# Multiplying the new rows of a graph network with both weight matrices before the aggregation instead of after it

### What is the reference?

```python
# layer 1
h = maximum(layernorm(x), 0)
cos = beta * (h @ h.T) / (norm2 @ norm2.T + 1e-07)
x = x + softmax(cos + (1 - adj) * -1e9, axis=1) @ h
# layer 2
h = maximum(layernorm(x), 0)
deg = clip(sum(adj, axis=1), 1)
x = x + h @ W_self + ((adj @ h) / deg) @ W_neigh
```

### What does the change do?

W_self and W_neigh are loaded and split ahead of the adjacency. For each group of 512 rows TensorE transposes h2 (fp32) and multiplies it with both matrices side by side, in two halves of two tiles; ScalarE and VectorE write h2 @ W_neigh as high and low halves into the table, and VectorE adds h2 @ W_self to the rows x. For steps 0 to 4 this is done among the pairs of the attention, in banks of the scores' ring; for steps 5 to 7 among the first chunks of the aggregation. What the aggregation yields is scaled by the degree and added to x by VectorE. The old transposes, copies and products behind the aggregation go, and so does GpSimd's low half. GpSimd's scales come one pair earlier.

```diff
+    EARLY = NS - 3
     RING = [("unit", 0), ("unit", 1), ("score", 0, 0), ("score", 0, 1), ("score", 1, 0), ("score", 1, 1), ("unit", 2)]
     for k in range(2, NP):
         RING += [("score", k, 0), ("score", k, 1)]
         if k % 2 == 0 and 3 <= k // 2 + 1 < NS:
             RING += [("unit", k // 2 + 1)]
+        for g in range(EARLY):
+            at = k - 2 - (FIRST[g + 1] + 8)
+            if at == 0:
+                RING += [("h2", g)]
+            if at in (1, 2):
+                RING += [("product", g, at - 1)]
+    RING += [("product", EARLY - 1, 1)]
...
+        def agg_bank(g, t):
+
+            return t // 2 * 4 + g % 2 * 2 + t % 2
+
+        def counts(g, t):
+
+            return ps[:, agg_bank(g, t):agg_bank(g, t) + 2, 2 * D]
+
+        def late_bank(i):
+
+            return 6 + i % 2
+
+        def h2_bank(s):
+
+            return 5 + AT["h2", s] % 3 if s < EARLY else late_bank(3 * (s - EARLY))
+
+        def product_bank(s, i):
+
+            return 5 + AT["product", s, i] % 3 if s < EARLY else late_bank(3 * (s - EARLY) + 1 + i)
+
+        def products_of(s, i, which):
+
+            return ps[:, product_bank(s, i), :].rearrange("p (t w d) -> p t w d", t=2, w=2)[:, :, which, :]
...
+            sp.dma_start(w_in[:, 0:D], w_neigh_in).then_inc(s_w, 16)
+            sp.dma_start(w_in[:, D:2 * D], w_self_in).then_inc(s_w, 16)
...
-                    if k == FIRST[done + 1] + 4:
+                    if k == FIRST[done + 1] + 3:
                         scales_of_x2(done)
-                    if k == FIRST[done + 1] + 8:
-                        second_low(done)
-            second_low(5)
...
-            second_low(6)
-            second_low(7)
...
+            def h2_high(s):
+
+                act.wait_ge(s_h2_t, s + 1)
+                act.activation(unit_hi(s * TPS, TPS), ps[:, h2_bank(s), :], ACT.Copy).then_inc(s_h2_hi, 1)
+
+            def second_high(s, i):
+
+                a = s * TPS + 2 * i
+                act.wait_ge(s_prod, 2 * s + i + 1)
+                act.activation(tab_v[:, a:a + 2, D:2 * D], products_of(s, i, 0), ACT.Copy, scale=TS / (HS * WS)).then_inc(s_hh2, 1)
...
+                    for s in range(EARLY):
+                        at = k - (FIRST[s + 1] + 6)
+                        if at == 0:
                             second_h(s, 0, 2)
-                        if k == FIRST[s + 1] + 7:
+                        if at == 1:
                             second_h(s, 2, TPS)
-                            second_high(s)
+                        if at == 4:
+                            h2_high(s)
+                        if at == 5:
+                            second_high(s, 0)
+                        if at == 6:
+                            second_high(s, 1)
...
+            second_high(EARLY - 1, 1)
+            second_h(5)
+            h2_high(5)
+            second_h(6)
+            second_high(5, 0)
+            second_high(5, 1)
+            h2_high(6)
+            second_high(6, 0)
+            second_high(6, 1)
+            second_h(7)
+            h2_high(7)
+            second_high(7, 0)
+            second_high(7, 1)
...
+            def split_weights():
+
+                dve.wait_ge(s_w, 32)
+                then(dve.tensor_scalar(w_hi, w_in, WS, None, ALU.mult))
+                dve.scalar_tensor_tensor(w_lo, w_in, WS, w_hi, ALU.mult, ALU.subtract).then_inc(s_wsplit, 1)
+
+            def h2_low(s):
+
+                dve.wait_ge(s_h2_hi, s + 1)
+                dve.tensor_tensor(unit_lo(s * TPS, TPS), ps[:, h2_bank(s), :], unit_hi(s * TPS, TPS), ALU.subtract
+                                  ).then_inc(s_h2_lo, 1)
+
+            def second_rows(s, i):
+
+                a = s * TPS + 2 * i
+                rows = x_v3[:, a:a + 2, 0:D]
+                dve.wait_ge(s_hh2, 2 * s + i + 1)
+                dve.scalar_tensor_tensor(rows, products_of(s, i, 1), 1.0 / (HS * WS), rows, ALU.mult, ALU.add).then_inc(s_own, 1)
+                dve.scalar_tensor_tensor(tab_v[:, a:a + 2, 0:D], products_of(s, i, 0), TS / (HS * WS),
+                                         tab_v[:, a:a + 2, D:2 * D], ALU.mult, ALU.subtract).then_inc(s_tab2, 1)
...
+                    if k == 4:
+                        split_weights()
+                    for g in range(EARLY):
+                        after = k - (FIRST[g + 1] + 8)
+                        if after == 0:
+                            h2_low(g)
+                        if after in (1, 2):
+                            second_rows(g, after - 1)
...
+            for s in range(EARLY, NS):
+                h2_low(s)
+                second_rows(s, 0)
+                second_rows(s, 1)
+
+            def add_aggregate(g, t, part):
+
+                dve.wait_ge(s_own, 2 * (g + 1))
+                row = x_row(g * TPS + t)
+                cols = slice(part * D, (part + 1) * D)
+                return dve.scalar_tensor_tensor(row, ps[:, agg_bank(g, t), cols], rden[:, t:t + 1], row, ALU.mult, ALU.add)
...
             g = NS - 1
             for t in range(TPS):
-                own, low = slice(t * D, (t + 1) * D), slice(ROWS + t * D, ROWS + (t + 1) * D)
-                bank = agg_bank(g) + t
                 dve.wait_ge(s_agg, g + t + 1)
-                then(dve.tensor_scalar(den_s[:, t:t + 1], ps[:, bank, 2 * D:TW], 1.0, None, ALU.max))
+                then(dve.tensor_scalar(den_s[:, t:t + 1], ps[:, agg_bank(g, t), 2 * D:TW], 1.0, TS, ALU.max, ALU.mult))
                 then(dve.reciprocal(rden[:, t:t + 1], den_s[:, t:t + 1]))
-                then(dve.tensor_scalar(neigh[:, own], ps[:, bank, 0:D], rden[:, t:t + 1], None, ALU.mult))
-                then(dve.scalar_tensor_tensor(neigh[:, own], ps[:, bank, D:2 * D], rden[:, t:t + 1], neigh[:, own],
-                                              ALU.mult, ALU.add))
-                if t == 0:
-
-                    dve.wait_ge(s_post_t, 2 * g)
-                then(dve.tensor_copy(neigh_p[:, own], neigh[:, own]))
-                dve.tensor_tensor(neigh_p[:, low], neigh[:, own], neigh_p[:, own], ALU.subtract).then_inc(s_neigh, 1)
-                if t == 1:
-                    result(g - 1, slice(0, ROWS), g)
-                if t == 2:
-                    result(g, slice(0, 2 * D), g + 1)
-            result(g, slice(2 * D, 3 * D), g + 2)
-            result(g, slice(3 * D, 4 * D), g + 3)
+                then(add_aggregate(g, t, 0))
+                add_aggregate(g, t, 1).then_inc(s_res, 1)
...
+            def h2_transposes(s):
+
+                pe.wait_ge(s_h2, TPS * (s + 1))
+                if s < EARLY:
+                    ring_free("h2", s)
+                else:
+                    late_free(3 * (s - EARLY))
+                for t in range(TPS):
+                    last = pe.transpose(ps[:, h2_bank(s), t * P:(t + 1) * P], h2_rows(s * TPS + t, s * TPS + t + 1), ident)
+                last.then_inc(s_h2_t, 1)
+
+            def h2_products(s, i):
+
+                if s < EARLY:
+                    ring_free("product", s, i)
+                else:
+                    late_free(3 * (s - EARLY) + 1 + i)
+                if s == 0 and i == 0:
+                    pe.wait_ge(s_wsplit, 1)
+                pe.wait_ge(s_h2_lo, s + 1)
+                for t in range(2):
+                    tile = s * TPS + 2 * i + t
+                    to = ps[:, product_bank(s, i), t * 2 * D:(t + 1) * 2 * D]
+                    pe.matmul(to, unit_lo(tile, 1), w_hi, start=t == 0, stop=False, skip_group_check=True)
+                    pe.matmul(to, unit_hi(tile, 1), w_lo, start=False, stop=False, skip_group_check=True)
+                    last = pe.matmul(to, unit_hi(tile, 1), w_hi, start=False, stop=True, skip_group_check=True)
+                last.then_inc(s_prod, 1)
...
+                for g in range(EARLY):
+                    after = k - (FIRST[g + 1] + 8)
+                    if after == 0:
+                        h2_transposes(g)
+                    if after in (1, 2):
+                        h2_products(g, after - 1)
...
+            def first_group(a, b):
+
+                for chunk in range(a, b):
+                    if chunk % 2 == 0:
+                        pe.wait_ge(s_tab2, chunk // 2 + 1)
+                    for t in ALL:
+                        last = aggregate(0, t, chunk)
+                return last
+
+            pe.wait_ge(s_elo, 2 * NP)
+            pe.wait_ge(s_evac, 2 * (NS - 1))
+            pe.wait_ge(s_tab2, 2 * EARLY)
+            first_group(0, 8)
+            h2_transposes(5)
+            first_group(8, 12)
+            h2_products(5, 0)
+            h2_products(5, 1)
+            h2_transposes(6)
+            first_group(12, 16)
+            h2_products(6, 0)
+            h2_products(6, 1)
+            h2_transposes(7)
+            first_group(16, 24)
+            h2_products(7, 0)
+            h2_products(7, 1)
+            first_group(24, T).then_inc(s_agg, 1)
             pe.wait_ge(s_evac, 2 * NS)
-            for b in range(2 * TPS):
```

(175 more changed lines are left out.)

### Where does the old version spend its time?

One profiled execution on the slowest core, in us unless ns is written; L12 is line 12 of the kernel. 1 busy time (PEld: TensorE's weight loads), 2 busy tenths in 40 slices (PEclk: granted clock), 3 DMA queues, 4 the chain that ended last, 5 costly groups with the idle time before them and its releaser, 6 DMA issues.

```text
span 500.9 us, 12746 instructions
## 1 busy us (share of the span) xinstructions
PE 471.2 (94%) x5392; PEld 397.7 (79%) x5392; DVE 279.8 (56%) x686; ACT 298.1 (60%) x427; POOL 297.0 (59%) x261
## 2 busy tenths in 40 slices
PE   0768999999999999999999999999799999999996
PEld 0636788888788888888888888877688888888895
DVE  6975666567566585656765856757632321322153
ACT  2979787866986759876798598688730201110121
POOL 3889887877897768986799688888750000000000
PEclk9989999999999999999999999999999999999999
DMA  8057865655776557754676476563010000000001
GB/s 248 12 183 282 273 204 175 224 178 183 252 249 221 181 161 249 245 217 157 225 244 236 167 227 223 205 196 107 3 34 1 22 22 22 1 22 22 22 1 43
DMA packets 31549, 74.39 MB, mean 149 GB/s; under 512 B 2560, under 2 KB 15104, under 8 KB 31488
## 3 DMA queue, kind: packets, MB, share of 16 engines
q1 hardware_dynamic: 31488, 73.54, 43.8%
HBM read 71.43 MB, written 2.10 MB: 147 GB/s over the span
## 4 chain that ended last, share of the span: by engine, by line
PE 87%; DVE 5%; POOL 3%; DMA 2%; ACT 2%; issue 1%; SPq 0%; POOLq 0%; DVEq 0%; ACTq 0%
PE ps L1078 23%; PE ps L941 17%; PE ps L952 9%; PE ps L1005 6%; PE ps L1002 6%; PE ps L1004 6%; PE ps L979 5%; PE ps L982 5%; PE ps L981 5%; PE ps L1063 2%; PE ps L1052 2%; DVE adj_t L665 1%; DVE adj_t L644 1%; DMA stage<-in_adj_dram 1%; DMA x_sb<-in_x_dram 1%
## 5 line engine op out<-in xcount | busy, mean ns | idle before, releaser
L407 POOL TENSOR_TENSOR near<-word,adj_t 128x1024 f32<-128x1024 f32 x72 | 145.2, 2016 | 57.4 <-DVE word L778 56.4
L561 ACT ACTIVATE word<-ps,small 128x512 f16<-128x512 f32 x144 | 135.6, 942 | 70.8 <-PE ps L941 67.0
L778 DVE TENSOR_TENSOR word<-ps,word 128x512 f16<-128x512 f32 x144 | 106.3, 739 | 105.4 <-ACT ps L562 105.3
L1078 PE MATMUL ps<-table,adj_t 128*128 128x257 f16 x1024 | 116.8, 274 | 0.0
L941 PE MATMUL ps<-unit_t 128*128 128x512 f16 x432 | 106.7, 381 | 4.7 <-DVE word L778 4.7
L1078 PEld LDWEIGHTS ps<-table,adj_t 128*128 128x128 fp8e4 x1024 | 99.3, 98 | 13.0
L562 ACT ACTIVATE ps<-ps,small 128x512 f32<-128x512 f32 x144 | 107.2, 744 | 0.0
L1002 PE MATMUL ps<-table,near 128*128 128x129 f16 x576 | 102.6, 219 | 4.0 <-POOL near L407 2.6
L1005 PE MATMUL ps<-table,near 128*128 128x129 f16 x576 | 102.8, 222 | 0.0
L1004 PE MATMUL ps<-table,near 128*128 128x128 f16 x576 | 102.6, 219 | 0.0
L979 PE MATMUL ps<-table,far 128*128 128x129 f16 x448 | 79.9, 219 | 0.3
(11 more groups left out here) (94 smaller groups left out, 490.6 us busy)
## 6 DMA issues: line engine op xcount, KB each, us to landing
stage<-in_adj_dram SPq DMA_DIRECT2D x128, 512.0 KB, 4.4
x_sb<-in_x_dram SPq DMA_DIRECT2D x4, 512.0 KB, 6.2
x_again<-in_x_dram SPq DMA_DIRECT2D x8, 256.0 KB, 5.6
out_dram<-x_sb SPq DMA_DIRECT2D x7, 256.0 KB, 2.3
out_dram<-x_sb SPq DMA_DIRECT2D x1, 192.0 KB, 2.0
stage<-in_L_gnn_W_neigh_dram SPq DMA_DIRECT2D x1, 64.0 KB, 2.6
stage<-in_L_gnn_W_self_dram SPq DMA_DIRECT2D x1, 64.0 KB, 2.5
out_dram<-x_sb SPq DMA_DIRECT2D x1, 64.0 KB, 1.7
```

What stands on the lines that cost most here:

```text
L407: pool.tensor_tensor(ring(near, k), ring(word, k), adj_t[:, near_adj(k)], ALU.mult).then_inc(s_near, 1)
L561: act.activation(half(word16, k, c, 0, HIGH, TPS), score(k, c), ACT.Exp, bias=exp_bias, scale=exp_scale)
L778: dve.tensor_tensor(half(word16, k, c, 0, LOW, TPS), score(k, c), half(word16, k, c, 0, HIGH, TPS), ALU.subtract).then_inc(s_elo, 1)
L1078: return pe.matmul(ps[:, agg_bank(g) + t, 0:TW], adj_t[:, at:at + P], tab(b), start=(b == 0), stop=(b == T - 1))
```

### How fast was the old version?

| what | value |
|---|---|
| time, median of 3 | 504.84 us (504.59 to 505.44) |
| profiled execution: its time; its span | 502.87 us; 500.9 us |
| busy TensorE, VectorE, ScalarE, GpSimd | 471.2, 279.8, 298.1, 297.0 us |
| granted TensorE clock, mean | 0.996 |
| chain that ended last | TensorE 87%, VectorE 5%, GpSimd 3%, DMA 2%, ScalarE 2% |
| low part of a word chunk on VectorE (128x512 from PSUM), mean | 0.739 us, 144 times |
| mask of the transposed words on VectorE (128x1024 from PSUM), mean | 1.222 us, 56 times |
| mask on GpSimd (128x1024), mean | 2.016 us, 72 times |
| the two exponentials of a chunk on ScalarE, mean | 0.942 and 0.744 us, 144 times each |
| 250 to 270 us: busy TensorE, VectorE, ScalarE, GpSimd | 19.95, 11.80, 18.18, 17.68 us |
| first matmul of the aggregation by the chain of waits | 363.52 us |

### Faster or slower?

New time over old: 1.0138, so slower.

The changed kernel took 511.32 us (median; 511.28 to 511.92), the kernel before 504.71 us on the same chip: ratio 1.0138, 95% interval 1.0123 to 1.0154. It is slower by 1.4%. The profiled execution took 511.28 us, its span is 509.5 us against 500.9 us before.

The account below looks back on a forecast made before the run. TensorE was taken to bound the kernel before and after. The terms -5.0 - 2.3 + 2.2 + 2.8 - 1.0 summed to -3.3 us, giving 501.5 us, range 499.0 to 504.3 us; faster 0.85.

Parts of the forecast that it names:

- Splitting the weights 0.3 us: In the attention: VectorE splitting the weights early adds 0.3 us, part of the 2.8 us added there.
- The old transposes and products against the new ones: Aggregation: 16 transposes and 24 matmuls leave, 4 transposes and 12 wider matmuls come; 0.6 us less a group, 5.0 over eight.
- The end, 2.1 us saved: Behind the aggregation: the 3.2 us chain from denominator to last result shrinks to four VectorE operations, about 1.15 us.
- Insertions into the attention: New items sharing three PSUM banks with the scores: most wait 0.1 to 0.3 us, about 2.5 us in all.
- 1.0 us that GpSimd gives back: End of the attention: GpSimd loses the table's low parts and scales ahead of the last masks, about 1 us back.
- The fear that each of fifteen insertions costs 0.7 us: Crowded VectorE and ScalarE in short steps: 0.7 us or more per insertion, tail waits adding up, 508 us; slower 0.07.
- The start of the aggregation, 2.2 us of standing: TensorE wants the last step's transposes 10.7 us into the aggregation, gets them near 13, behind ScalarE's copies: 2.2 us.

### Why was the prediction wrong?

The main cause: the change puts the weights, until VectorE has split them at pair 4, into the buffer to which SyncE reloads the first step's rows of x at pair 8. That reload now waits for the split, until 64.57 us instead of going out at 51.28 us, and the adjacency loads behind it in SyncE's queue wait too; the next one leaves at 64.99 us instead of 55.09 us. TensorE runs dry near 72 us, stands for 3.2 and again for 1.3 us, and then works at half clock for some microseconds: granted 0.50 from 76 to 82 us, where the eight transposes at 81 us take 1.71 us instead of 0.88. Step 0 ends 8.0 us later. With only this reload moved four pairs later the kernel took 505.2 us instead of 511.3, and step 0 ended 7.4 us sooner. With only such a wait added to the kernel before, its span grew from 500.9 to 507.2 us, all of it in step 0, and its time from 504.4 to 509.5 us. A second miss is smaller: with the reload alone put right, 505.2 us would still have been above the forecast's range (up to 504.3 us), by waits at the start of the aggregation.

Point by point:

- "Splitting the weights 0.3 us" is the step that failed. The forecast priced the split by itself and did not ask what else waits for it: the reload of x, and behind it the adjacency loads. Measured in step 0: 8.0 us, 7.4 of them the late reload and about 0.7 the split. The split was undersized too: beside a busy GpSimd its operations took 1.76 and 1.23 us; in the kernel before they took 0.68 us, partly beside GpSimd, and 0.42 us, with GpSimd idle. The Trainium skill, SBUF — State Buffer, "SBUF: two separate sides", says that some VectorE operations, among them those with two SBUF inputs (against a GpSimd operation that reads SBUF), and GpSimd exclude each other from a shared port pair for a whole instruction. The trace agrees: with the split at pair 0 the two-input operation took 2.12 us and ended 0.3 us behind GpSimd's mask, which had begun 0.2 us ahead of it.
- The old transposes and products against the new ones, 5.0 us saved over eight groups: right, but for what is counted twice with the end. Four fp32 transposes take 0.44 us and the 256-column matmuls start 0.11 us apart.
- The end, 2.1 us saved: right, 2.2 us. The forecast counted the last transposes and products twice, here and in the 5.0 us; they are about 0.6 us.
- Insertions into the attention, 2.5 us of waits less 1.0 us that GpSimd gives back: near in sum, 10.6 us of growth for 8.85 us of work, so 1.7 us, and partly by luck. The first three groups cost 2.05, 2.05 and 1.96 us for 1.77 us of work each, so their nine insertions waited about 0.1 us or less apiece, the low end of the forecast. The last two groups, together with the end of the attention, cost 1.0 us more than their work; what GpSimd gave back there was not measured apart. The fear that each of fifteen insertions costs 0.7 us did not come true; the time came out on that side for another reason.
- The start of the aggregation, 2.2 us of standing until ScalarE has written the last step's new rows behind two copies: right, 2.0 us. It went when the rows were put ahead of the copies, which made the kernel 1.3 us faster, as a wait of 0.7 us came up behind it. But this stretch holds some 5.3 us of waits (21.2 us for 10.6 us of aggregation and 5.3 us of the new work). The largest missed one, 1.9 us, is VectorE leaving its conditional: the first operation behind it starts 2.2 us late. With the same operations inside the branch, in the kernel with the reload moved, that wait vanished and the time fell from 505.2 to 502.0 us. By the traces that is 2.2 us of standing and 1.6 us of a clock that fell in one traced execution and not in the other; only the first part is shown to come from the branch. The Trainium skill, Runtime: NRT & Kernel Launch, "Instruction fetch mechanics", says that a taken branch out of the pages at hand makes the engine fetch code first. The traces show those 2.2 us and that they go when the operations stand inside the branch; that it is a fetch is argued from the page, not shown.

With the reload moved four pairs later, VectorE's rows inside the branch and ScalarE's order changed, the same moved products took 500.7 us against 504.4 us before, by the spans of the traces 498.8 against 500.9 us: the forecast of the work was sound and that of the waits was not.

### What carries over to other kernels?

When a change parks data in a borrowed buffer, find who fills that buffer next and what stands behind it in the same queue; a wait on a queue that issues in order is a wait on everything it has still to issue, and it must be open before the queue reaches it. Price a stall of a full TensorE with what the clock may do afterwards, here 1.6 us more or nothing. Look in the trace for idle time of an engine behind a conditional, here 2.5 us of VectorE, and put what is urgent inside the branch.

### What did the runs show of the hardware?

- TensorE's granted clock fell from 2.4 to 1.2 GHz after stalls of a few microseconds, but not after each one. In the changed kernel it fell during 75 to 78 us, after 72 to 75 us with TensorE busy for 0.12 of 3 us. With the load moved alone it fell behind 380 to 390 us, busy for 5.9 of 10 us with no single wait above 2.0 us; in the changed kernel the same work with the same idle time (387.4 to 397.4 us, busy for 5.9 of 10 us) kept the full grant. So the same waits cost 1.6 us more in one execution and nothing in another; what decides it is open.
- VectorE stood 2.5 us between its last operation in a branch and the first one behind it, and 0.3 us with that operation inside the branch; in the kernel before it stood 2.8 us at that place.
- A VectorE operation that took 0.42 us with GpSimd idle took 2.12 us beside a GpSimd operation.
